# A four-layer graph network: the steps of all five engines in another order, more copies on ScalarE, the second result stored in four transfers

**Profiler page.** How to read it: one execution, slowest core, us unless ns; L and a number is a source line. 1 busy time by engine, 2 the same in 40 slices (tenths; PEclk the granted TensorE clock), 3 DMA queues, 4 the chain that set the end, 5 groups by cost and what they waited for, 6 DMA issues and landing times.

```text
span 391.4 us, 9211 instructions; the slowest of 8 cores (390.1 to 391.7 us)
## 1 busy us (share of the span) xinstructions
PE 373.8 (96%) x3312; PEld 327.7 (84%) x3312; DVE 300.8 (77%) x714; ACT 250.8 (64%) x516; POOL 92.2 (24%) x103
## 2 busy tenths in 40 slices
...
DMA packets 16044, 32.86 MB, mean 84 GB/s; under 512 B 2816, under 2 KB 2816, under 8 KB 15488
## 3 DMA queue, kind: packets, MB, share of 16 engines
...
## 4 chain that ended last, share of the span: by engine, by line
PE 85%; DVE 4%; DMA 3%; issue 3%; ACT 2%; SPq 1%; POOL 0%; DVEq 0%; ACTq 0%
PE all_turn_bank L934 15%; PE all_dense L317 9%; PE all_dense L319 9%; PE all_dense L318 9%; PE all_score_bank L927 8%; PE all_mix_bank L948 8%; PE all_bank L317 5%; PE all_bank L318 5%; PE all_bank L319 5%; PE all_bank L1198 4%; PE all_bank L1197 3%; DMA shared_adj_arrived<-adj 2%; PE all_dense L905 1%; DMA all_stack<-shared_parts 1%; PE all_bank L1201 1%
## 5 line engine op out<-in xcount | busy, mean ns | idle before, releaser
L1258 ACT ACTIVATE all_prob<-all_prob,all_low 128x512 f32<-128x512 f32 x128 | 91.5, 718 | 8.3 <-DVE all_low L1504 7.7
L934 PE MATMUL all_turn_bank<-shared_ident,all_prob 128*128 128x128 f32 x512 | 73.2, 274 | 0.7 <-ACT all_probT L1264 0.4
L934 PEld LDWEIGHTS all_turn_bank<-shared_ident,all_prob 128*128 128x128 f32 x512 | 59.4, 140 | 11.7 <-issue 3.7
L927 PE MATMUL all_score_bank<-all_stack 128*128 128x512 f32 x128 | 50.8, 444 | 0.8 <-DMA all_stack<-shared_parts 0.8
L1504 DVE CUSTOM_DVE_ANT_0 all_prob<-all_score_bank,shared_bias_arrived 128x512 f32<-128x512 f32 x64 | 42.5, 684 | 6.4 <-PE all_turn_bank L934 4.8
L1264 ACT ACTIVATE all_probT<-all_turn_bank 128x512 f32<-128x512 f32 x73 | 42.0, 591 | 7.3 <-PE all_turn_bank L934 7.0
L1504 DVE CUSTOM_DVE_ANT_0 all_prob<-all_score_bank,shared_no_edge 128x512 f32<-128x512 f32 x64 | 42.6, 683 | 1.7 <-PE all_score_bank L927 1.3
L1512 DVE COPY all_probT<-all_turn_bank 128x512 f32<-128x512 f32 x55 | 37.2, 683 | 3.0 <-PE all_turn_bank L934 2.9
L948 PE MATMUL all_mix_bank<-all_probT,all_value 128*32 128x128 f32 x1024 | 33.2, 275 | 0.0
L948 PEld LDWEIGHTS all_mix_bank<-all_probT,all_value 128*32 128x32 f32 x1024 | 26.4, 109 | 5.5 <-issue 5.1
L927 PEld LDWEIGHTS all_score_bank<-all_stack 128*128 128x128 f32 x128 | 21.8, 189 | 4.5 <-issue 2.0
...
## 6 DMA issues: line engine op xcount, KB each, us to landing
...
shared_xres<-x SPq DMA_DIRECT2D x4, 256.0 KB, 6.9
...
```

What stands on the lines that cost most here:

```text
L927: pe.matmul(score_bank[:, n % SCORES], stack[b][:, 0, h, q * P:(q + 1) * P], stack[b][:, 1, h], start=True, stop=True).then_inc(scores, 1)
L934: mm = pe.transpose(turn_bank[:, n % 2, b * P:(b + 1) * P], prob[:, n % PROBS, b * P:(b + 1) * P], ident[:])
L1258: act.activation(prob[:, n % PROBS], prob[:, n % PROBS], ACT.Exp, bias=low[s][:, column(i, g):column(i, g) + 1], scale=-1.0, accum_out=tot ...
```

**Timings so far.**

| what | before |
|---|---|
| timed runs, us | 393.95, 414.2, 430.42 (median 414.2) |
| profiled execution, us | 393.66 |
| span of its slowest core, us | 391.7 |
| TensorE matmul busy, us (share) | 373.8 (96%) |
| VectorE busy | 300.8 (77%) |
| ScalarE busy | 250.8 (64%) |
| GpSimd busy | 92.2 (24%) |
| granted TensorE clock of the eight cores | 0.990 to 0.994 |
| chain that ended last | PE 85%, DVE 4%, DMA 3%, issue 3%, ACT 2% |

**Computes.**

```python
# layer 0
q, k, v = nx @ wq, nx @ wk, nx @ wv                      # nx = layer norm of x
attn = softmax(einsum('bhqd,bhkd->bhqk', q, k) / np.sqrt(HD) + bias)   # bias: 0.1 * adj, -inf without an edge
x1 = x + einsum('bhqk,bhkd->bqhd', attn, v).reshape(b, s, d) @ wo
x = x1 + gelu(_ln(x1) @ w1) @ w2
# layer 1: the same attention without the edge term, then a layer norm
# layer 2: single-head attention, scale 1/sqrt(256), then a layer norm
# layer 3
weight = mask / (mask.sum(-1, keepdims=True) + 1e-8)     # mask = (adj == label), four labels
agg = einsum('dbmn,bnh->bmdh', weight, x).reshape(b, n, 4 * H)
out = relu(agg @ Wd.T)
r = sigmoid(out @ Wri.T + x @ Wrh.T); z = sigmoid(out @ Wzi.T + x @ Wzh.T)
n = tanh(out @ Wni.T + r * (x @ Wnh.T))
x = layer_norm((1 - z) * n + z * x)
```

**Modification.** The order of the steps is another one on all five engines. The `copy` steps on ScalarE go from 73 to 100 of 128, those on VectorE from 55 to 28. By pass, ScalarE has 19, 29, 26 and 26 of 32 after the change. The last result of graph 1 leaves in four transfers of one tile each, where it was two transfers of two tiles. Which operations there are, and their shapes, are the same otherwise. Of the orders only samples are shown.

```diff
         "pe": """
-            warm.0@0 turna.0@0 turna.1@0 warm.2@0 warm.3@0 qk.0@0 qk.1@0 v.0@0 v.1@0 qk.2@0 qk.3@0 score.0@0 turna.0@1
-            score.1@0 score.2@0 turna.1@1 turn.0@0 score.3@0 score.4@0 turn.1@0 score.5@0 warm.4@0 score.6@0 turn.2@0
+            warm.0@0 turna.0@0 turna.1@0 warm.2@0 warm.3@0 qk.0@0 qk.1@0 qk.2@0 qk.3@0 v.0@0 v.1@0 turna.0@1 score.0@0
+            score.1@0 score.2@0 turna.1@1 score.3@0 score.4@0 turn.0@0 score.5@0 turn.1@0 warm.4@0 score.6@0 turn.2@0
...
         "act": """
-            copy.4@1 exp.6@1 exp.7@1 exp.8@1 copy.5@1 exp.9@1 copy.6@1 copy.7@1 copy.8@1 copy.9@1 exp.10@1 exp.11@1
-            copy.10@1 exp.12@1 lineb.0@0 fhib.0@0 exp.13@1 fhib.1@0 exp.14@1 exp.15@1 exp.16@1 gelu.0@0 gelu.1@0
-            gelu.2@0 gelu.3@0 exp.17@1 exp.18@1 exp.19@1 exp.20@1 gelu.4@0 exp.21@1 exp.22@1 gelu.5@0 gelu.6@0 raw.0@1
+            exp.6@1 exp.7@1 copy.5@1 copy.6@1 exp.8@1 exp.9@1 copy.7@1 exp.10@1 exp.11@1 copy.8@1 copy.9@1 exp.12@1
+            copy.10@1 copy.11@1 exp.13@1 copy.12@1 exp.14@1 copy.13@1 lineb.0@0 fhib.0@0 fhib.1@0 exp.15@1 exp.16@1
+            exp.17@1 gelu.0@0 gelu.1@0 copy.14@1 gelu.2@0 copy.15@1 gelu.3@0 gelu.4@0 copy.16@1 gelu.5@0 exp.18@1
...
         "dve": """
-            flob.0@0 row.15@1 flob.1@0 row.16@1 copy.12@1 copy.13@1 row.17@1 copy.14@1 lo.0@0 lo.1@0 lo.2@0 copy.15@1
-            row.18@1 lo.3@0 row.19@1 row.20@1 row.21@1 copy.16@1 row.22@1 copy.17@1 copy.18@1 sum.0@0 sum.1@0 lo.4@0
+            row.13@1 row.14@1 end_gatebias.0@0 norm2.0@0 row.15@1 row.16@1 lineb.1@0 row.17@1 flob.0@0 flob.1@0 row.18@1
+            lo.0@0 row.19@1 lo.1@0 row.20@1 lo.2@0 lo.3@0 sum.0@0 row.21@1 row.22@1 sum.1@0 copy.19@1 lo.4@0 lo.5@0
...
         "sp": """
-            end_store.0@1 end_store.1@1
+            end_store.1@1 end_store.2@1 end_store.3@1
...
                     elif k == "end_store":
-                        end_finished.wait(sp, g, 2 * i + 2)
-                        sp.dma_start(out[g][:, 2 * i:2 * i + 2], end_rows_out[g][:, 2 * i:2 * i + 2]).then_inc(end_stored.of(g), 16)
-                for g in range(GRAPHS):
-                    end_stored.wait(sp, g, 32)
+                        tiles = slice(i, i + 1) if g else slice(2 * i, 2 * i + 2)
+                        end_finished.wait(sp, g, tiles.stop)
+                        sp.dma_start(out[g][:, tiles], end_rows_out[g][:, tiles]).then_inc(end_stored.of(g), 16)
+                end_stored.wait(sp, 0, 32)
+                end_stored.wait(sp, 1, 16 * NT)
```

More of the change, by code:

```diff
@@ L87 @@
[L87 to L126, removed]
@@ new lines @@
+            score.1@0 score.2@0 turna.1@1 score.3@0 score.4@0 turn.0@0 score.5@0 turn.1@0 warm.4@0 score.6@0 turn.2@0
+            score.7@0 turn.3@0 score.8@0 score.9@0 turn.4@0 v.0@1 turn.5@0 turn.6@0 score.10@0 v.1@1 turn.7@0 score.11@0
+            score.12@0 turn.8@0 score.13@0 turn.9@0 qk.0@1 score.14@0 turn.10@0 turn.11@0 score.15@0 mix.0@0 mix.1@0
+            score.16@0 turn.12@0 score.17@0 turn.13@0 qk.1@1 turn.14@0 score.18@0 turn.15@0 score.19@0 mix.2@0
+            score.20@0 turn.16@0 turn.17@0 score.21@0 qk.2@1 score.22@0 turn.18@0 turn.19@0 score.23@0 score.24@0
@@ new lines @@
+            turn.20@0 turn.21@0 score.25@0 mix.3@0 turn.22@0 score.26@0 turn.23@0 score.27@0 turn.24@0 mix.4@0
+            score.28@0 score.29@0 turn.25@0 score.30@0 turn.26@0 qk.3@1 turn.27@0 turn.28@0 score.31@0 score.0@1
+            score.1@1 turn.29@0 score.2@1 turn.30@0 mix.5@0 mix.6@0 turn.31@0 score.3@1 turn.0@1 spread.0@0 turn.1@1
+            score.4@1 spread.1@0 score.5@1 score.6@1 turn.2@1 mix.7@0 turn.3@1 turn.4@1 score.7@1 score.8@1 score.9@1
+            mix.0@1 score.10@1 turn.5@1 turn.6@1 project.0@0 turn.7@1 score.11@1 project.1@0 turn.8@1 score.12@1
@@ new lines @@
+            turn.9@1 score.13@1 score.14@1 turn.10@1 turn.11@1 mix.1@1 turn.12@1 score.15@1 turn.13@1 score.16@1
+            score.17@1 turnb.0@0 turnb.1@0 turn.14@1 score.18@1 mix.2@1 score.19@1 score.20@1 turn.15@1 up.0@0 up.1@0
+            score.21@1 up.2@0 up.3@0 turn.16@1 up.4@0 turn.17@1 score.22@1 up.5@0 down.0@0 score.23@1 turn.18@1 down.1@0
+            up.6@0 turn.19@1 up.7@0 score.24@1 turn.20@1 score.25@1 turn.21@1 mix.3@1 down.2@0 down.3@0 turn.22@1
+            turn.23@1 score.26@1 turna.0@2 turna.1@2 score.27@1 turn.24@1 score.28@1 score.29@1 turn.25@1 qk.0@2
@@ new lines @@
+            turn.26@1 qk.1@2 turn.27@1 score.30@1 turn.28@1 score.31@1 mix.4@1 mix.5@1 turn.29@1 turn.30@1 qk.2@2
+            spread.0@1 turn.31@1 mix.6@1 mix.7@1 spread.1@1 score.0@2 v.0@2 score.1@2 qk.3@2 score.2@2 project.0@1
+            score.3@2 project.1@1 turn.0@2 turn.1@2 score.4@2 score.5@2 turn.2@2 turn.3@2 score.6@2 v.1@2 score.7@2
+            turn.4@2 score.8@2 turn.5@2 turnb.0@1 turnb.1@1 turn.6@2 score.9@2 score.10@2 mix.0@2 score.11@2 up.0@1
+            up.1@1 up.2@1 up.3@1 turn.7@2 turn.8@2 score.12@2 up.4@1 score.13@2 down.0@1 turn.9@2 turn.10@2 score.14@2
@@ new lines @@
+            down.1@1 up.5@1 score.15@2 up.6@1 score.16@2 turn.11@2 turn.12@2 up.7@1 mix.1@2 mix.2@2 turn.13@2 turn.14@2
+            score.17@2 down.2@1 turn.15@2 score.18@2 score.19@2 down.3@1 turn.16@2 turn.17@2 score.20@2 turna.0@3
+            score.21@2 turn.18@2 score.22@2 turna.1@3 score.23@2 turn.19@2 mix.3@2 score.24@2 qk.0@3 turn.20@2
+            score.25@2 turn.21@2 qk.1@3 turn.22@2 turn.23@2 score.26@2 qk.2@3 score.27@2 score.28@2 turn.24@2 score.29@2
+            turn.25@2 fold.0@2 score.30@2 score.31@2 turn.26@2 turn.27@2 fold.1@2 turn.28@2 score.0@3 mix.4@2 mix.5@2
@@ new lines @@
+            score.1@3 turn.29@2 turn.30@2 score.2@3 spread.0@2 turn.31@2 mix.6@2 mix.7@2 spread.1@2 score.3@3 turn.0@3
+            qk.3@3 score.4@3 turn.1@3 score.5@3 score.6@3 project.0@2 turn.2@3 project.1@2 turn.3@3 score.7@3 score.8@3
+            v.0@3 turn.4@3 score.9@3 turn.5@3 v.1@3 turn.6@3 score.10@3 turn.7@3 turnx.0@2 turnx.1@2 score.11@3
+            score.12@3 mix.0@3 mix.1@3 score.13@3 turn.8@3 score.14@3 turn.9@3 query.0@2 turn.10@3 query.1@2 turn.11@3
+            score.15@3 score.16@3 turn.12@3 value.0@2 score.17@3 turn.13@3 turn.14@3 score.18@3 mix.2@3 turn.15@3
@@ new lines @@
+            score.19@3 score.20@3 turn.16@3 score2.0@2 mix.3@3 score.21@3 score.22@3 turn.17@3 score2.1@2 turn.18@3
+            turn.19@3 turn2.0@2 score.23@3 score2.2@2 turn.20@3 score.24@3 score.25@3 turn.21@3 value.1@2 score.26@3
+            turn.22@3 turn.23@3 score2.3@2 turn2.1@2 score.27@3 score.28@3 score.29@3 turn.24@3 mix2.0@2 turn2.2@2
+            score.30@3 turn.25@3 turn.26@3 mix.4@3 turn.27@3 score.31@3 turn.28@3 mix2.1@2 turn2.3@2 turn.29@3 mix2.2@2
+            mix2.3@2 turn.30@3 turn.31@3 spread.0@3 mix.5@3 mix.6@3 mix.7@3 spread.1@3 turnout.0@2 warm.6@2 turnout.1@2
@@ new lines @@
+            project.0@3 project.1@3 map.0@2 map.1@2 map.2@2 map.3@2 warm.7@2 end_turnx.0@1 end_turnx.1@1 warm.8@2
+            end_label.0@0 end_label.1@0 end_value.0@1 end_query.0@1 end_label.2@0 end_value.1@1 end_label.3@0
+            end_query.1@1 end_label.4@0 end_label.5@0 end_score.0@1 end_score.1@1 end_label.6@0 end_turn.0@1
+            end_label.7@0 end_score.2@1 end_turn.1@1 end_map.4@0 end_score.3@1 end_mix.0@1 end_map.5@0 end_turn.2@1
+            end_mix.1@1 end_map.6@0 end_turn.3@1 end_mix.2@1 end_map.7@0 end_mix.3@1 end_label.8@0 end_label.9@0
@@ new lines @@
+            end_label.10@0 end_label.11@0 end_turnout.0@1 end_turnout.1@1 end_label.12@0 end_label.13@0 end_label.14@0
+            end_label.15@0 end_map.0@1 end_map.1@1 end_map.2@1 end_map.3@1 end_turn3.0@0 end_turn3.1@0 end_label.0@1
+            end_label.1@1 end_label.2@1 end_gate.0@0 end_label.3@1 end_gate.1@0 end_label.4@1 end_label.5@1 end_gate.2@0
+            end_label.6@1 end_label.7@1 end_map.4@1 end_map.5@1 end_map.6@1 end_gate.3@0 end_map.7@1 end_gate.4@0
+            end_label.8@1 end_label.9@1 end_label.10@1 end_label.11@1 end_label.12@1 end_label.13@1 end_gate.5@0
@@ L135 @@
[L135 to L139, removed]
@@ new lines @@
+            whi.3@0 qhi.3@0 square.1@0 steep.0@1 val.0@0 square.0@1 val.1@0 linea.0@1 exp.0@0 exp.1@0 exp.2@0 fhia.0@1
+            copy.0@0 fhia.1@1 exp.3@0 exp.4@0 copy.2@0 exp.5@0 copy.3@0 exp.6@0 copy.4@0 exp.7@0 copy.5@0 exp.8@0
+            exp.9@0 val.0@1 steep.1@1 copy.8@0 exp.10@0 exp.11@0 square.1@1 qhi.0@1 val.1@1 exp.12@0 copy.11@0 exp.13@0
+            exp.14@0 copy.12@0 exp.15@0 exp.16@0 exp.17@0 copy.14@0 qhi.1@1 copy.15@0 exp.18@0 copy.16@0 exp.19@0
+            exp.20@0 exp.21@0 copy.18@0 copy.19@0 exp.22@0 copy.20@0 exp.23@0 exp.24@0 copy.22@0 copy.23@0 exp.25@0
@@ new lines @@
+            qhi.2@1 exp.26@0 exp.27@0 copy.25@0 exp.28@0 exp.29@0 exp.30@0 copy.28@0 qhi.3@1 exp.31@0 copy.29@0 exp.0@1
+            wide.0@0 exp.1@1 exp.2@1 copy.0@1 exp.3@1 copy.1@1 exp.4@1 exp.5@1 mixhi.0@0 copy.3@1 copy.4@1 mixhi.1@0
```

(63 more changed lines are left out.)

129 lines of the change are left out of this document (48 added, 81 removed).

**Forecast.** TensorE was taken to bound the kernel almost everywhere; from 393.7 us, savings of 1.5 us (order), 0.8 us (copies) and some 0.4 us (last transfer) made 391.0 us, with 385.5 to 398.0 us holding it 8 times in 10.

**Effect.** The kernel now needs 5.8% more time.

The kernel became slower. Six timed runs of the kernel after took 416.51 to 421.48 us (median 417.7), beside a median of 395.5 us for the kernel before; the ratio is 1.0583, with a 95% interval of [1.0555, 1.0611]. That is some 23 us, where 391.0 us was predicted. Of the first three runs of before two (414.2 and 430.42 us) were disturbed; three more took 394.69 to 395.66 us, and the ratio leaves the disturbed ones out.

What follows compares the result with a forecast made beforehand.

Steps and rivals of the forecast that it cites:

- 17.8 us of idle time: TensorE over the 392 us span: matmuls busy 374.18 us; 3.7 us idle at the start, 9.15 at the end, 5.0 between.
- The 27 copies are worth 0.8 us: Copies moved from VectorE to ScalarE: each awaited one ends 92 ns sooner; if a third are such, 0.8 us saved.
- cost 8 us if ScalarE holds them back: Moved copies wait behind exponentials on ScalarE, 0.3 us each: 8.1 us more, some 402 us; slower by over 2% had chance 0.06.
- 283 was forecast: VectorE's busy time in us after 27 copies of 683 ns, 18.4 us in all, leave it.
- 267 was forecast: ScalarE's busy time in us after taking 27 copies of 591 ns, 16.0 us in all.
- A better order gives back 1.5 us: In the 360 us between start and end, a better order recovers 1.5 of TensorE's 5.0 us visible idle time.
- Four transfers at the end save 0.4 us: Last store of 256 KB, 2.4 us from issue to landing: halving it, the other half leaving sooner, saves some 0.4 us.

**Why the prediction was wrong.**

It said 391.0 us, within 385.5 to 398.0, with a chance of 0.06 for slower by over 2%. The kernel took 417.7 us, a ratio of 1.0583 [1.0555, 1.0611]. The main cause is the new order of GpSimd's list: with that list alone put back, the kernel took 402.4 us, by the ratios to before 15.2 us less. The other 7.7 us lie in the new order of SyncE's transfers: with both lists put back it took 394.96 us, a ratio of 1.0002 [0.9979, 1.0024] to before.

- **TensorE bounds this kernel almost everywhere, so another order can recover only part of 17.8 us of idle time.** The reading of the profile was right and the step from it was wrong: this is the step that failed. Idle time bounds what an order can win, not what it can lose. How late a result may come before TensorE waits for it, the idle time does not show: at the five places where the moved GpSimd work made TensorE wait in the kernel after (14.7 us in sum on the profiled core), it had waited for at most 0.3 us before. The sum had no term for a loss, and the lists of GpSimd and of SyncE (which issues the transfers), which changed too, were not looked at: they cost 15.2 and 7.7 us.
- **How GpSimd's list costs the time.** GpSimd is busy for 92 us before and 96 us after, and TensorE waits for none of the moved splits (a split makes the high and the low part of a weight) at the places named. What counts is what runs beside them. When the splits of late weights ran during a layer norm, its eight VectorE instructions took 8.5 us instead of 3.4, and TensorE waited 5.4 us, on all eight cores. Two VectorE subtractions of 0.69 us, for the low parts of the MLP's hidden tiles, took 4.3 us beside the split of w2. Moving only the four splits in the kernel before, ahead of a GpSimd step that waits for the transposes behind the norm, made it 403.8 us from 395.9 (1.0191 [1.0112, 1.0269]) with the same stretched norm and a wait of 5.5 us. The old order had a guard in it: a GpSimd step that waits for what follows the norm stood ahead of the splits and kept the engine quiet.
- The Trainium skill, page "SBUF — State Buffer", section "Who interferes with whom", says that VectorE and GpSimd share one pair of SBUF ports, that a VectorE instruction with two SBUF inputs contends with a GpSimd instruction that reads SBUF, and that one in a two-port mode contends with GpSimd too. The trace agrees on which instructions stretch. Those with two SBUF inputs do: the norm before the last transposes goes from 475 to some 1150 ns, the subtractions from 0.69 to 2.15 us on average (4.3 / 2). The masking of the scores and the copies out of PSUM, with at most one input in SBUF, stay at 684 to 686 ns in the kernel after. The norm of graph 0 at 84 us reads one tensor in SBUF and stretches as well, from 407 to 1444 ns; whether it runs in a two-port mode no trace here shows.
- **The clock.** TensorE's granted clock was full in the kernel before from the first stretch up to 380 us. In the kernel after it is 0.83 from 80 to 100 us, where TensorE waited 4.1 us, and 0.83 from 280 to 300 us, where it waited 5.4. Each is 6.8 us at 1.2 GHz instead of 2.4. So a wait is paid more than once: the four splits moved in the kernel before added 5.5 us of waiting and 8 us of time.
- **The 27 copies are worth 0.8 us, or cost 8 us if ScalarE holds them back.** Neither shows. With GpSimd's and SyncE's lists put back, the copies stayed on ScalarE and the time was that of before to 0.25%; the copies alone were not run, so a small gain or loss that the new order cancels is not excluded. VectorE's busy time fell to 286.9 us there, where 283 was forecast; in the kernel after it was 300.9 us, since the stretched instructions ate what the copies had freed. ScalarE came to 259.9 us where 267 was forecast: the new order loads its function tables twelve times in place of fourteen, 1.28 us each, and the rest was not traced. The way in which the prediction let the kernel be slower, through ScalarE, was the wrong way.
- **A better order gives back 1.5 us.** With GpSimd's and SyncE's lists put back, the new order on the three other engines gave back nothing measurable.
- **Four transfers at the end save 0.4 us.** From the last transposes to the end of the span it is 7.4 us before and 7.3 after. The term was read from the wrong row besides: the 2.4 us from issue to landing are those of a store of graph 0, and graph 1's took 2.1 us for 256 KB before and 1.9 for 128 KB after.
- **The start.** The prediction's sum has no term for the first 20 us. SyncE's list put adjacency ahead of the bias columns and the value weights; TensorE's wait for the normed features behind the columns grew from 1.2 us to between 2.2 and 5.3 us, the granted clock of the first 20 us fell from 1.00 to between 0.83 and 0.95, and the first score came at 26.2 us in place of 22.1 (medians of the cores). With the first ten transfers put back, on top of GpSimd's list, it came at 22.2 us and the kernel took 399.9 us in place of 402.4. The rest of SyncE's 7.7 us lies in the later transfers and is not settled.
